# A padded copy of the decays in memory, a third buffer for query results, and weight loads spread over the tokens of a recurrent scan

## The chip, the cores and the metric

The kernel runs on one core of a Trainium2 chip, in one launch. Its time is the device time of that core in microseconds (us), the median of several executions. The engines are named as the profile names them: PE (TensorE, with PEld for its weight loads), DVE (VectorE), ACT (ScalarE), POOL (GpSimd) and SP (SyncE, which here only issues DMAs and waits). DMAs that SP issues go into a queue (SPq) that the 16 DMA engines of the core work off.

## What is computed

A small vision model on 32 images of 96 x 96 pixels: patches become tokens (36 patches and two class tokens, T = 38 for each image, 256 numbers each), then a recurrent cell runs over the tokens, then attention and a mixture of experts follow. The part that matters here is the recurrent cell: eight heads of 32 numbers, each with a state S of 32 x 32, updated once a token.

```python
def step(S, inp):
    k, v, q, beta = inp
    kn = k / (jnp.linalg.norm(k, axis=-1, keepdims=True) + 1e-06)
    retrieved = jnp.einsum('bhij,bhj->bhi', S, kn)
    delta = v - retrieved
    S = jnp.tanh(beta[..., None] * S + delta[..., None] * kn[..., None, :])
    Sq = jnp.einsum('bhij,bhj->bhi', S, q)
    out = Sq * jax.nn.silu(Sq)
    return (S, out)
S_final, outs = jax.lax.scan(step, S0, (k_all, v_all, q_all, beta_all))
cell_out = outs.transpose(1, 0, 2, 3).reshape(b, t, h * n)
y = jnp.einsum('btm,dm->btd', cell_out, W_out)
```

Here `beta` is a sigmoid (the decay of the state), and the batch `b` is the 32 images.

## The kernel before

The program is a row of stages with a barrier between them: `front_stage` (patch projection, norms, keys, queries, values and decays), `scan_stage` (the recurrence), then the output of the cell, rotary projections, attention, the router, the experts and the sum of their results. Nothing of a later stage runs before the scan has ended, apart from DMAs that the scan itself issues.

**Tiles.** Tokens lie in tiles of 128 rows: 4 tokens (STEPS) of 32 images, 10 tiles (NT), the last with two tokens. The front stage makes one tile after the other. The decays of a tile go to DRAM with `store_beta` (L94 to L98), since the scan needs them in another layout: the tensor `beta_rows` (L1536) has for each tile, each of 4 groups of images (B4) and each of 4 copies (COPIES) four rows, one a token, of 8 x 256 numbers (8 KB). So the rows of one token lie 4 rows, 32 KB, apart from group to group and from copy to copy.

**The scan's data.** The state of all images is held in two halves, `state0` and `state1`, of 128 partitions x 1024 numbers. For each token `load_beta` (L88 to L91) reads the 16 rows of the token and writes each to 8 partitions, 128 partitions of 8 KB, 1 MB in all, into one of four buffers (AHEAD = 4). `load_values` (L83) reads the token's values.

**One token** (t), for each half a in turn: PE computes the retrieved values from state and keys (`retrieved`, L611), DVE masks them (L592), PE forms the update (`update`, L629); POOL multiplies state and decays into `new_state` (L551); DVE subtracts the update from that product (L597); ACT takes the tanh back into the state (`tanh`, L558). With the new state PE also computes the results of the queries (`outs`, L619), which ACT copies from PSUM into `o_buf` (`out`, L567 to L572). ACT's order in a token is: tanh of half 0, copy of the next token's turned keys (L564), copy of the query results of the token before, tanh of half 1.

**The picks.** When the four tokens of a tile are in `o_buf`, eight DMAs (`pick`, L511, one a head, 16 KB each) carry them into `o_all`, where the rows lie as the next stage needs them. `o_buf` holds two tiles: the copy at the first token of tile i waits until the picks of tile i - 2 have landed (L570, L571). The picks of a tile are issued two a token by `quarter` (L515).

**SP's order in the scan** (L507 to L542): first the loads of 12 weights of later stages (`later`), then values and decays of tokens 2 and 3 (those of tokens 0 and 1 were loaded in the front stage); then for each token t the values and decays of token t + 3, which wait until PE and POOL have used up the buffer that they go to (L524, L528), and two picks.

```python
for t, src, arrived in later:
    sp.dma_start(t[:], d[src]).then_inc(arrived, 16)
for t in range(2, AHEAD):
    ahead(t)
for t in range(T):
    if 1 <= t and t + AHEAD - 1 < T:
        ahead(t + AHEAD - 1)
    if t > STEPS:
        quarter(*divmod(t - STEPS - 1, STEPS))
```

Of the kernel before, what the change touches and what calls it, by code (L numbers as in the profile page):

```python
# [6 lines left out]
ACT = mybir.ActivationFunctionType  # L7
AX = mybir.AxisListType
F32 = mybir.dt.float32
# [3 lines left out]
P = 128  # L13
# [3 lines left out]
E = 256  # L17
# [6 lines left out]
NH_CELL, NCELL = 8, 32  # L24
B4 = P // NCELL
B8 = IMAGES // B4
# [8 lines left out]
NT = -(-TOKENS // P)  # L35
STEPS = P // IMAGES
# [3 lines left out]
COPIES = 4  # L40
# [42 lines left out]
def load_values(sp, v_rows, vrow, t, s, row_in):  # L83

    sp.dma_start(vrow[s][:], v_rows[t // STEPS, :, t % STEPS].rearrange("n b a e -> n (b a) e")).then_inc(row_in[s], 16)


def load_beta(sp, beta_rows, beta, t, s, beta_in):  # L88

    rows = beta_rows[t // STEPS, :, :, t % STEPS].rearrange("n c (a f) -> (n c) a f", a=1)  # L90
    sp.dma_start(beta[s][:], rows.broadcast_to([B4 * COPIES, NCELL // COPIES, B8 * E])).then_inc(beta_in[s], 16)  # L91


def store_beta(sp, beta_rows, vb, i, b_out):  # L94

    for n in range(B4):
        rows = vb[IMAGES * n:IMAGES * (n + 1)].rearrange("q (c e) -> q c e", c=1).broadcast_to([IMAGES, COPIES, E])
        sp.dma_start(beta_rows[i, n].rearrange("c s (b e) -> (s b) c e", e=E), rows).then_inc(b_out, 16)  # L98


def front_stage(nc, d, ps, h_all, ident, later, kbd, qbd, v_rows, beta_rows, vrow, beta, S, zeroed, row_in,
# [10 lines left out]
    with Mem(nc, "front") as m:  # L112
# [29 lines left out]
        def _(sp):  # L142
# [9 lines left out]
            def store(i):  # L152
                s = i % V
                sp.wait_ge(b_ready, i + 1)
                store_beta(sp, beta_rows, vb[:, s], i, b_out[s])
                sp.wait_ge(p2_ready, i + 1)
                sp.dma_start(v_rows[i].rearrange("n s b a e -> (n s b) (a e)"),
                             parts[:, s].rearrange("p a e -> p (a e)")).then_inc(v_out[s], 16)
# [315 lines left out]
def scan_stage(nc, d, ps, kbd, qbd, v_rows, beta_rows, o_all, vrow, beta, S, ident, const, const_in,  # L474
# [9 lines left out]
    HALF = B8 // 2  # L484
    W = NH_CELL * NCELL
    U, R, O, KT = 0, 4, 6, 7
    with Mem(nc, "scan") as m:
        sel, mask = const
        Tb = [m.sb(f"new_state{a}", [P, HALF * W]) for a in range(2)]
        D = [m.sb(f"delta{a}", [P, W]) for a in range(2)]  # L490
        kts = m.sb("keys_turned", [P, 2, 2, P])
        obuf = m.sb("o_buf", [P, 2, STEPS, 2, W])
        beta = beta + [m.sb(f"beta{s}", [P, B8 * E]) for s in range(2, AHEAD)]
        vrow = vrow + [m.sb(f"v_row{s}", [VROWS, E], BF16) for s in range(2, AHEAD)]
        row_in, beta_in = (sems + [m.sem(f"{n}{s}") for s in range(2, AHEAD)] for n, sems in (
# [3 lines left out]
        o_done, o_out, kt_done, kt_out = (m.sem(n) for n in ("o_done", "o_out", "kt_done", "kt_out"))  # L499
# [5 lines left out]

        @block.sync
        def _(sp):  # L507
            for t, src, arrived in later:
                sp.dma_start(t[:], d[src]).then_inc(arrived, 16)

            def pick(i, h):  # L511
                sp.dma_start(o_all[:, i, NCELL * h:NCELL * (h + 1)],
                             obuf[h::NH_CELL, i % 2, :, :, NCELL * h:NCELL * (h + 1)]).then_inc(o_in[i], 16)

            def quarter(i, s):  # L515
                if s == 0:
                    sp.wait_ge(o_out, STEPS * (i + 1))
                for h in range(2 * s, 2 * s + 2):
                    pick(i, h)

            def ahead(t):
                if t >= AHEAD:
                    for a in range(2):
                        sp.wait_ge(v_done[a], t + 1 - AHEAD)  # L524
                load_values(sp, v_rows, vrow, t, t % AHEAD, row_in)
                if t >= AHEAD:
                    for a in range(2):
                        sp.wait_ge(t_ready[a], t + 1 - AHEAD)  # L528
                load_beta(sp, beta_rows, beta, t, t % AHEAD, beta_in)

            for t in range(2, AHEAD):
                ahead(t)
            for t in range(T):
                if 1 <= t and t + AHEAD - 1 < T:
                    ahead(t + AHEAD - 1)
                if t > STEPS:
                    quarter(*divmod(t - STEPS - 1, STEPS))
            for t in range(T, STEPS * NT + 1):
                quarter(*divmod(t - STEPS - 1, STEPS))
            sp.wait_ge(o_out, T)  # L540
            for h in range(NH_CELL):
                pick(NT - 1, h)  # L542
# [11 lines left out]
        @block.scalar  # L554
        def _(act):
            def tanh(a, t):
                act.wait_ge(a_ready[a], t + 1)
                act.activation(S[a][:], Tb[a][:], ACT.Tanh).then_inc(s_ready[a], 1)  # L558

            def keys(t):  # L560
                act.wait_ge(kt_done, t + 1)
                if t >= 2:
                    act.wait_ge(u_done[1], t - 1)
                act.activation(kts[:, t % 2].rearrange("q a n -> q (a n)"), ps[:, KT, 0:2 * P], ACT.Copy  # L564
                               ).then_inc(kt_out, 1)

            def out(t):  # L567
                act.wait_ge(o_done, 2 * t + 2)
                i, s = t // STEPS, t % STEPS
                if s == 0 and i >= 2:  # L570
                    act.wait_ge(o_in[i - 2], 16 * NH_CELL)  # L571
                act.activation(obuf[:, i % 2, s].rearrange("q a m -> q (a m)"), ps[:, O, :], ACT.Copy).then_inc(o_out, 1)  # L572

            keys(0)
            for t in range(T):
                tanh(0, t)
                if t + 1 < T:
                    keys(t + 1)
                if t >= 1:
                    out(t - 1)  # L580
                tanh(1, t)
            out(T - 1)
# [950 lines left out]

def build(nc, d, out):
    v_rows = nc.dram_tensor("v_rows", (NT, B4, STEPS, B8, PARTS, E), BF16).ap()
    beta_rows = nc.dram_tensor("beta_rows", (NT, B4, COPIES, STEPS, B8 * E), F32).ap()  # L1536
    x_slots = nc.dram_tensor("x_slots", (SLOTS, E), F32).ap()
    y_slots = nc.dram_tensor("y_slots", (SLOTS, E), F32).ap()
    with nc.psum_tensor("ps", [P, 8, 512], F32) as ps, Mem(nc) as m:
# [5 lines left out]
        with Mem(nc) as rows:  # L1545
            o_all = xh_all
            o_in = [rows.sem(f"o_in{i}") for i in range(NT)]
# [137 lines left out]
```

## Time and profile before

| | |
|---|---|
| median of 3 runs | 862.89 us (858.49 to 865.75) |
| profiled execution | 861.71 us, its span 859.9 us |
| the scan's DMA issues begin | 112.36 us |
| first work of the next stage | 342.19 us |
| POOL busy over the span | 357.6 us (42%), of it 179.2 us the 76 products of L551 |
| DMA packets | 96.27 MB, mean 112 GB/s |

The profile is of one execution. Times within it count from the span's start; what the profile doesn't see of an execution is the difference of 861.71 and 859.9 us. A row of the timeline gives start, duration, engine, line, operation, out<-in and in brackets the idle time ahead of it with what ended that; consecutive instructions of one line are merged (x2). A row of the waits gives who waited for whom, total us, times, and the longest. DMA share is the mean busy share of the 16 DMA engines, and a landing is the time from a DMA's issue to the arrival of its last byte.

### The profile page before, as it was taken

How to read it: one execution, taken by the hardware profiler on the slowest of the kernel's cores; microseconds unless marked ns; L12 is line 12 of the kernel's file. 1: busy time of each engine (PE TensorE's matmuls, PEld its weight loads, DVE VectorE, ACT ScalarE, POOL GpSimd, SP SyncE). 2: the span in 40 equal slices, each digit the busy share in tenths (PEclk: the TensorE clock that was granted, in tenths of full speed). 3: DMA queues.
4: the chain of work that ended last, by engine and by line, in shares of the span. 5: the costliest groups of instructions: out<-in, count | busy, mean ns of one | idle time of the engine just before them, and what ended most of it. 6: DMA issues, size and time to landing. Idle time of an engine off the chain costs nothing. (4 is left out here: it accounts for less than half of the span.)

```text
span 859.9 us, 13404 instructions
## 1 busy us (share of the span) xinstructions
PE 647.9 (75%) x4580; PEld 410.9 (48%) x4581; DVE 359.9 (42%) x743; ACT 290.4 (34%) x603; POOL 357.6 (42%) x338
## 2 busy tenths in 40 slices
PE   5987667768887874869588885601999999999930
PEld 4654323323333331647377774501666676666620
DVE  2677745536565643534477663530111111111113
ACT  1434524435555544630154552200222222222200
POOL 3577658859898973003666630054000000000035
PEclk9999969979999987769799998555999999999975
DMA  8364389969998951400000001992010101010014
GB/s 292 101 174 129 101 215 218 216 162 223 209 214 202 220 143 19 166 0 1 15 2 1 0 0 59 417 415 81 19 37 24 37 24 37 24 37 24 25 61 135
DMA packets 52547, 96.27 MB, mean 112 GB/s; under 512 B 17400, under 2 KB 40984, under 8 KB 47512
## 3 DMA queue, kind: packets, MB, share of 16 engines
q1 hardware_dynamic: 50584, 90.46, 38.5%
q0 software_dynamic: 1920, 5.25, 1.9%
q8 instruction: 26, 0.43, 0.2%
q14 instruction: 17, 0.14, 0.1%
HBM read 76.15 MB, written 18.22 MB: 110 GB/s over the span
## 5 line engine op out<-in xcount | busy, mean ns | idle before, releaser
L551 POOL TENSOR_TENSOR new_state<-beta,state 128x1024 f32<-128x1024 f32 x76 | 179.2, 2365 | 43.2 <-ACT state L558 27.1
L597 DVE TENSOR_TENSOR new_state<-new_state,ps 128x1024 f32<-128x1024 f32 x76 | 92.8, 1221 | 95.6 <-PE ps L629 70.3
L558 ACT ACTIVATE state<-new_state 128x1024 f32<-128x1024 f32 x76 | 80.3, 1057 | 96.2 <-DVE new_state L597 96.2
L1512 POOL DMA_INDIRECT y_rows<-y_slots,slot_hi x10 | 10.0, 1002 | 240.0 <-PEq L58 237.2
L1470 DVE TENSOR_TENSOR hidden<-ps,gate 128x352 f32<-128x352 f32 x52 | 27.3, 525 | 165.6 <-ACT gate L1454 165.6
L629 PE MATMUL ps<-delta,keys_turned 32*128 32x256 f32 x608 | 59.1, 458 | 29.4 <-DVE delta L592 29.2
L1414 PE MATMUL ps<-expert_wd,hiddenT 128*128 (+1 forms) x312 | 76.8, 388 | 1.0 <-ACT hiddenT L1447 1.0
L1401 PE MATMUL ps<-expert_wg,xT_tile 128*128 x208 | 71.5, 467 | 0.6 <-ACT xT_tile L1438 0.6
L1401 PE MATMUL ps<-expert_wu,xT_tile 128*128 x208 | 70.9, 464 | 0.0
L619 PE MATMUL ps<-state,queries_by_group 128*32 128x256 f32 x608 | 51.5, 413 | 17.2 <-ACT o_buf L572 16.0
L1414 PEld LDWEIGHTS ps<-expert_wd,hiddenT 128*128 128x128 f32 (+1 forms) x312 | 55.1, 189 | 15.5 <-issue 9.9
L629 PEld LDWEIGHTS ps<-delta,keys_turned 32*128 32x128 f32 x608 | 27.5, 197 | 67.2 <-issue 67.2
L1454 ACT ACTIVATE gate<-ps 128x352 f32<-128x352 f32 x52 | 24.1, 464 | 90.3 <-PE ps L1401 90.3
L611 PE MATMUL ps<-state,keys_by_group 128*32 128x256 f32 x608 | 52.5, 419 | 0.0
L1401 PEld LDWEIGHTS ps<-expert_wu,xT_tile 128*128 128x128 f32 x208 | 40.1, 193 | 22.6 <-issue 1.0
L974 POOL TENSOR_TENSOR k_masked<-k_rot,head_mask_t 128x304 f32<-128x304 f32 x64 | 50.8, 824 | 0.0
L1401 PEld LDWEIGHTS ps<-expert_wg,xT_tile 128*128 128x128 f32 x208 | 38.0, 193 | 18.1 <-issue 1.9
L1445 ACT ACTIVATE hiddenT<-ps 128x640 f32<-128x640 f32 x26 | 18.3, 704 | 79.0 <-PE ps L1392 79.0
L1379 PE MATMUL ps<-ident,x_tile 128*128 128x128 f32 x52 | 10.2, 279 | 38.6 <-DMA x_tile<-x_slots 38.6
L619 PEld LDWEIGHTS ps<-state,queries_by_group 128*32 128x32 f32 x608 | 17.4, 116 | 41.6 <-ACT o_buf L572 29.6
L1171 POOL DMA_INDIRECT x_slots<-xh_all,slot_hi x10 | 10.0, 1000 | 65.6 <-DVE slot_lo L1311 62.8
L198 PE MATMUL ps<-tok_w,tok_x 128*128 128x256 f32 x120 | 31.7, 422 | 6.4 <-DMA tok_w<-in_tok_W 6.4
(203 smaller groups left out, 1094.4 us busy)
## 6 DMA issues: line engine op xcount, KB each, us to landing
beta<-beta_rows SPq DMA_DIRECT2D x38, 1024.0 KB, 11.6
expert_wd<-in_wd SPq DMA_DIRECT2D x1, 6144.0 KB, 33.4
expert_wg<-in_wg SPq DMA_DIRECT2D x8, 704.0 KB
expert_wu<-in_wu SPq DMA_DIRECT2D x8, 704.0 KB
beta_rows<-betas SPq DMA_DIRECT2D x40, 128.0 KB, 2.2
tok_x<-in_xT SPq DMA_DIRECT2D x10, 384.0 KB, 4.3
x_slots<-empty_slot SPq DMA_DIRECT2D x1, 3328.0 KB, 11.8
x_tile<-x_slots SPq DMA_DIRECT2D x26, 128.0 KB, 2.1
```

What stands on the lines that cost most here:

```text
L198: mm = pe.matmul(ps[:, XW + i % 2, 0:E], x[:, i % RING, c, :], w[:, c, :], start=(c == 0), stop=(c == DC - 1))
L551: pool.tensor_tensor(Tb[a][:], beta[t % AHEAD][:, HALF * W * a:HALF * W * (a + 1)], S[a][:], ALU.mult).then_inc(t_ready[a], 1)
L558: act.activation(S[a][:], Tb[a][:], ACT.Tanh).then_inc(s_ready[a], 1)
L597: dve.tensor_tensor(tb, tb, ps[:, U:U + HALF, W * a:W * a + W], ALU.subtract).then_inc(a_ready[a], 1)
L611: mm = pe.matmul(ps[32 * b:32 * b + 32, R + a, 0:W], columns(kbd, t, HALF * a + b), S[a][:, W * b:W * b + W], start=False, stop=True)
L619: mm = pe.matmul(ps[32 * b:32 * b + 32, O, W * a:W * a + W], columns(qbd, t, HALF * a + b), S[a][:, W * b:W * b + W], start=True, stop=True)
L629: mm = pe.matmul(ps[:, U + b, W * a:W * a + W], kts[rows, t % 2, a, :], D[a][rows, :], start=True, stop=True)
L974: mul = pool.tensor_tensor(km[:, s, c, k], keys.broadcast_to([P, HG, T]), mask.broadcast_to([P, HG, T]), ALU.mult)
L1401: mm = pe.matmul(ps[:, bank + k, 0:HALF], xT[:, s, i * P:(i + 1) * P], w[:, ds(e, 1), i, k * HALF:(k + 1) * HALF].rearrange("q a n -> q (a ...
L1414: mm = pe.matmul(ps[:, Y, 0:E], hT[0:w, 1 - s, j, :], wd[0:w, ds(e, 1), j, :].rearrange("q a n -> q (a n)"), start=(j == 0), stop=(j == FULL))
L1454: act.activation(g[:, s, k * HALF:(k + 1) * HALF], ps[:, G + k, 0:HALF], ACT.Silu).then_inc(g_ready, 1)
L1470: dve.tensor_tensor(h[:, s, k * HALF:(k + 1) * HALF], ps[:, U + k, 0:HALF], g[:, s, k * HALF:(k + 1) * HALF], ALU.mult).then_inc(h_ready, 1)
```

## The change

Three edits.

One: `beta_rows` gets STEPS + 1 rows for each copy instead of STEPS. The fifth row is never written or read. The rows of one token now lie 40 KB apart.

Two: `o_buf` holds three tiles (KEEP = 3) instead of two, and the copy at the first token of tile i waits for the picks of tile i - 3.

Three: the 12 weight loads leave the head of SP's queue. One is issued for each of tokens 0 to 11, after that token's decays and ahead of its picks.

```diff
-        sp.dma_start(beta_rows[i, n].rearrange("c s (b e) -> (s b) c e", e=E), rows).then_inc(b_out, 16)
+        sp.dma_start(beta_rows[i, n, :, 0:STEPS].rearrange("c s (b e) -> (s b) c e", e=E), rows).then_inc(b_out, 16)
...
+    KEEP = 3
...
-        obuf = m.sb("o_buf", [P, 2, STEPS, 2, W])
+        obuf = m.sb("o_buf", [P, KEEP, STEPS, 2, W])
...
-            for t, src, arrived in later:
-                sp.dma_start(t[:], d[src]).then_inc(arrived, 16)
+            def weights(i):
+                if i < len(later):
+                    t, src, arrived = later[i]
+                    sp.dma_start(t[:], d[src]).then_inc(arrived, 16)
...
-                             obuf[h::NH_CELL, i % 2, :, :, NCELL * h:NCELL * (h + 1)]).then_inc(o_in[i], 16)
+                             obuf[h::NH_CELL, i % KEEP, :, :, NCELL * h:NCELL * (h + 1)]).then_inc(o_in[i], 16)
...
+                weights(t)
                 if t > STEPS:
...
-                if s == 0 and i >= 2:
-                    act.wait_ge(o_in[i - 2], 16 * NH_CELL)
-                act.activation(obuf[:, i % 2, s].rearrange("q a m -> q (a m)"), ps[:, O, :], ACT.Copy).then_inc(o_out, 1)
+                if s == 0 and i >= KEEP:
+                    act.wait_ge(o_in[i - KEEP], 16 * NH_CELL)
+                act.activation(obuf[:, i % KEEP, s].rearrange("q a m -> q (a m)"), ps[:, O, :], ACT.Copy).then_inc(o_out, 1)
...
-    beta_rows = nc.dram_tensor("beta_rows", (NT, B4, COPIES, STEPS, B8 * E), F32).ap()
+    beta_rows = nc.dram_tensor("beta_rows", (NT, B4, COPIES, STEPS + 1, B8 * E), F32).ap()
```

SP's queue at the scan's start before the change (L509 the weights, L85 the values, L91 the decays; the first two pairs are those of tokens 2 and 3):

```order
L506 UNCONDITIONAL_BRANCH [waits barrier_Pool_Activation_PE_DVE_SP_release]
L509 DMA W_out_t<-in_W_out 128x512
L509 DMA g_t<-in_g 128x2
L509 DMA wq_t<-in_wq 128x512
...
L509 DMA head_mask_t<-in_head_mask 128x8
L85 DMA v_row<-v_rows 96x1x256
L91 DMA beta<-beta_rows 128x1x2048
L85 DMA v_row<-v_rows 96x1x256
L91 DMA beta<-beta_rows 128x1x2048
L85 DMA v_row<-v_rows 96x1x256 [waits scan_v_done1,scan_v_done0]
```

The same place after it (L513 the weights):

```order
L508 UNCONDITIONAL_BRANCH [waits barrier_Pool_Activation_PE_DVE_SP_release]
L85 DMA v_row<-v_rows 96x1x256
L91 DMA beta<-beta_rows 128x1x2048
L85 DMA v_row<-v_rows 96x1x256
L91 DMA beta<-beta_rows 128x1x2048
L513 DMA W_out_t<-in_W_out 128x512
L85 DMA v_row<-v_rows 96x1x256 [waits scan_v_done1,scan_v_done0]
L91 DMA beta<-beta_rows 128x1x2048 [waits scan_t_ready1,scan_t_ready0]
L513 DMA g_t<-in_g 128x2
```

The decays of tokens 2 and 3 moved past twelve weight loads, and each of those now stands behind the decays of a token.

ACT around the first copy that waits for picks, before the change (token 8, the first of tile 2; L572 is the copy, L558 the tanh of a half):

```order
L558 ACTIVATE state<-new_state 128x1024 [waits scan_a_ready0]
L564 ACTIVATE keys_turned<-ps 128x256 [waits scan_u_done1,scan_kt_done]
L572 ACTIVATE o_buf<-ps 128x512 [waits core_o_in0,scan_o_done]
L558 ACTIVATE state<-new_state 128x1024 [waits scan_a_ready1]
L558 ACTIVATE state<-new_state 128x1024 [waits scan_a_ready0]
```

After it, the first such copy (L577) is that of token 12, the first of tile 3:

```order
L563 ACTIVATE state<-new_state 128x1024 [waits scan_a_ready0]
L569 ACTIVATE keys_turned<-ps 128x256 [waits scan_u_done1,scan_kt_done]
L577 ACTIVATE o_buf<-ps 128x512 [waits core_o_in0,scan_o_done]
L563 ACTIVATE state<-new_state 128x1024 [waits scan_a_ready1]
L563 ACTIVATE state<-new_state 128x1024 [waits scan_a_ready0]
```

The wait for the picks of tile 0 (`o_in0`) moved from token 8's copy to token 12's; behind it on ACT stands the tanh of half 1.

## Rows read from the trace of the kernel before

**Rows 1.** Waits in the scan, 112 to 341 us: who waited, total us, times, longest

```profile
POOL new_state L551 <- ACT state L558: 27.1, 34, 4.8
...
ACT o_buf L572 <- DMA xh_all<-o_buf: 15.0, 6, 6.3
POOL new_state L551 <- DMA beta<-beta_rows: 12.0, 9, 3.2
```

**Rows 2.** Timeline of one token: start us, us, engine, line, idle before

```profile
206.24 4.73 POOL L551 TENSOR_TENSOR new_state<-beta,state 128x1024 f32<-128x1024 f32 x2 [0.19 <-ACT state L558]
...
208.70 1.22 DVE L597 TENSOR_TENSOR new_state<-new_state,ps 128x1024 f32<-128x1024 f32 x1 [0.93 <-PE ps L629]
...
209.95 1.06 ACT L558 ACTIVATE state<-new_state 128x1024 f32<-128x1024 f32 x1 [1.43 <-DVE new_state L597]
...
211.15 2.38 POOL L551 TENSOR_TENSOR new_state<-beta,state 128x1024 f32<-128x1024 f32 x1 [0.19 <-ACT state L558]
```

**Rows 3.** Timeline of POOL in the scan: tokens 3, 8, 10 and 37

```profile
133.76 4.68 POOL L551 TENSOR_TENSOR new_state<-beta,state 128x1024 f32<-128x1024 f32 x2 [1.01 <-DMA beta<-beta_rows]
...
163.33 4.68 POOL L551 TENSOR_TENSOR new_state<-beta,state 128x1024 f32<-128x1024 f32 x2 [1.21 <-DMA beta<-beta_rows]
...
181.43 2.35 POOL L551 TENSOR_TENSOR new_state<-beta,state 128x1024 f32<-128x1024 f32 x1 [4.78 <-ACT state L558]
...
326.48 4.73 POOL L551 TENSOR_TENSOR new_state<-beta,state 128x1024 f32<-128x1024 f32 x2 [0.20 <-ACT state L558]
```

**Rows 4.** DMA issues of the program: out<-in, times, KB each, median us to landing

```profile
beta<-beta_rows SPq DMA_DIRECT2D x38, 1024.0 KB, 11.6
...
v_row<-v_rows SPq DMA_DIRECT2D x38, 48.0 KB
...
xh_all<-o_buf SPq DMA_DIRECT2D x80, 16.0 KB, 6.9
...
W_out_t<-in_W_out SPq DMA_DIRECT2D x1, 256.0 KB, 2.6
```

**Rows 5.** Windows of the scan and of the experts' weight loads (last: clock, DMA share, GB/s)

```profile
125.00:155.00 30.00, 23.23 (x272) 9.63 (x264) 15.35 (x20) 14.13 (x20) 22.08 (x10) 0.94 1.03 219
...
545.00:560.00 15.00, 8.59 (x43) 8.28 (x41) 6.80 (x54) 3.86 (x8) 0.00 (x0) 0.50 1.02 415
```

**Rows 6.** Decay loads (L91): issues at 118.7, at 126 to 165, and at 306.5 us

```profile
L91 SPq DMA_DIRECT2D beta<-beta_rows x1: 561/561/561, 118.7 to 118.7; - x1
...
DMA to landing us min/median/max: 9.3/9.3/9.3
...
L91 SPq DMA_DIRECT2D beta<-beta_rows x6: 544/551/1027, 132.8 to 163.0; - x6
...
DMA to landing us min/median/max: 15.9/18.3/18.9
...
L91 SPq DMA_DIRECT2D beta<-beta_rows x1: 556/556/556, 306.5 to 306.5; - x1
...
DMA to landing us min/median/max: 10.4/10.4/10.4
```

**Rows 7.** Timeline of SP's issues at the scan's start

```profile
112.36 0.35 SPq L509 DMA_DIRECT2D W_out_t<-in_W_out  x1
...
117.51 0.47 SPq L509 DMA_DIRECT2D head_mask_t<-in_head_mask  x1
118.03 0.68 SPq L85 DMA_DIRECT2D v_row<-v_rows  x1
118.74 0.56 SPq L91 DMA_DIRECT2D beta<-beta_rows  x1
```

**Rows 8.** Timeline of ACT: the two tanh of token 1

```profile
124.76 1.06 ACT L558 ACTIVATE state<-new_state 128x1024 f32<-128x1024 f32 x1 [2.31 <-DVE new_state L597]
...
127.82 1.06 ACT L558 ACTIVATE state<-new_state 128x1024 f32<-128x1024 f32 x1 [1.25 <-DVE new_state L597]
```

**Rows 9.** SP's waits over the program

```profile
SPq L528 <- POOL new_state L551: 78.0, 29, 5.3
```

## Prediction

> **What bounds the kernel now.** I read the waits of the stretch from 112 to 341 us first, because all edits but one act there: it is the recurrent scan, 38 tokens one after the other. GpSimd's product of state and decays (L551) stands still for 27.1 us until a tanh of ScalarE and for 12.0 us until a load of decays; ScalarE's copy of query results (L572) waits 15.0 us for picks that empty its buffer [rows 1]. Then I read the timeline to see what one token costs without such waits. In [rows 2] GpSimd's first half runs from 206.24 for half of 4.73 us, VectorE's subtraction follows at 208.70, ScalarE's tanh at 209.95, and the next token's product starts at 211.15. That loop, 2.37 + 1.22 + 1.06 us and the hand-offs, closes in 4.91 us, and GpSimd's two halves fill 4.73 us of it. So 4.92 us a token is the floor of this scan, and no edit touches it.
>
> Against the floor stands the GpSimd timeline [rows 3]. Token 3 starts at 133.76, the last token (x2 at 326.48) ends at 326.48 + 4.73 = 331.21: 197.4 us for 35 tokens, 5.64 each. From 133.76 to 163.33 there are five tokens of 5.91 us, each started by a landing of decays. The row at 181.43 waits 4.78 us for a tanh, but that tanh stood behind the copy that waited for picks, for 6.3 us at the longest [rows 1]. So two kinds of stall alternate: the transfers are late, or ScalarE is.
>
> Both come from the DMA queues. A token moves 1024 KB of decays, 48 KB of values and two picks of 16 KB [rows 4], 1104 KB or 1.13 MB. In 4.92 us that is 230 GB/s. The engines were full in 125 to 155 us (share 1.03) and moved 219 GB/s [rows 5]: 5.16 us a token by bytes alone. Six loads issued between 126 and 165 us took 15.9 to 18.9 us to land [rows 6], three queued behind each other.
>
> **Part one: the free row.** Each of the 16 rows of 8 KB that a load reads (4 groups of images, 4 copies), eight times each, started 32 KB after the one before; now 40 KB. Packets, bytes and issue cost are the same, and the store writes the same pieces at other addresses, so the only thing it can move is the rate of these loads. No row of the trace shows these rows at another distance. Bounds: below, nothing changes and 219 GB/s stays; above, the same 16 engines, as full, move the experts' weights from 545 to 560 us at 415 GB/s [rows 5], so neither engines nor queue hold the loads at half. A loss, with 40 KB worse than 32, no row excludes and none suggests; I leave it to the slow end of the rivals. What decides is a threshold, not the exact rate: the load must come down from 5.91 to 4.92 us a token, a factor 1.20, 263 GB/s. That is a fifth of the way from 219 to 415. Of the two ends I take "above the threshold": the low rate belongs to this one source pattern, and the edit changes that pattern alone.
>
> The Trainium skill speaks against it. DMA: Bandwidth & Descriptors, section "Latency and other measured facts", has loads at a row pitch of 512 KiB at 207 GB/s in each direction, of 2 MiB at 164 and of 4 MiB at 103, and says a few KiB of padding brings the last back to full. 32 KB lies far under the smallest pitch listed, which lost next to nothing, so by that page the free row would give nothing and the sum would be that of the first rival. The trace does show a rate cut to half, which the page's figures for so small a pitch don't explain; no run here shows what the padding does.
>
> **Part two: weights one a token.** Before, twelve weight loads stand in SP's queue from 112.36 to 118.03, ahead of the decays of token 2 [rows 7]. Now the values and decays of tokens 2 and 3 go first: 118.74 - 118.03 + 112.36 = 113.07 us, 5.67 earlier. The load of token 2 took 9.3 us [rows 6], so it lands by 122.4 at the latest, where the product can't start before the tanh of token 1, ending at 124.76 + 1.06, plus 0.14 of hand-off [rows 8]: 125.96. The second half follows the tanh at 127.82, so starts 129.02 and ends 131.36, and token 3 starts at 131.4 instead of 133.76. Gain 2.4 us. The weights' issues (5.67 / 12, 0.47 us each) now lie after the decays of their token and ahead of its picks. SP has room for them: it waits 78.0 us for products before it may issue decays [rows 9], and the picks have the slack of part three; without both, 12 x 0.47 = 5.7 us would come back. Seven of the twelve have 256 KB [rows 4]; in those tokens the queues must move 1.39 MB in 4.92 us, 283 GB/s. Between 263 and 283 GB/s some tokens would wait 0.4 us each, 3 us in all. The weights are read only after the scan, so their later landing costs nothing.
>
> **Part three: results kept for three tiles.** The copy at a tile's first token waits for the picks of the tile three back instead of two. Four tokens more are 4 x 4.92 = 19.7 us of slack against a longest wait of 6.3 us [rows 1]: the 15.0 us go, and with them the tanh and products behind them. The copies and picks themselves stay. What is late next is the loads: the stalls were the time in which transfers caught up. So this part is worth its full price only if part one is.
>
> **The sum.** Token 3 at 131.4, 35 tokens of 4.92 us are 172.2, end of the last product at 303.6 against 331.21: 27.6 us. What follows (last picks, the later stages) starts after the scan and shifts along with it. The profiled execution took 861.7 us (span 859.9): 834.1. It lies 1.2 us under the median of the runs, 862.9, so I forecast 835.
>
> **Rivals.** A: the free row does nothing. Then loads run back to back from token 2 (lands 122.4) with 7 x 256 KB, 1.84 MB or 8.4 us at 219 GB/s, in between: token 37 lands at 130.8 + 35p and the last product ends 4.9 later, where p is the time of a token's transfers. By bytes p is 5.16. Landings over the whole scan, from 118.7 + 9.3 = 128.0 to 306.5 + 10.4 = 316.9, give 188.9 / 35 = 5.40 [rows 6], with stalls in which nothing was asked for. Five tokens in a row had 5.91. With 5.16 the product ends at 316.3, 14.9 us early: 848. With 5.40, 856; with 5.6 at 331.7: 863. For it: the page above, and the even 219 GB/s. Against it: 415 GB/s elsewhere.
>
> B, the other side: the free row does nothing and the loads settle at 5.91 us. Before, ScalarE's stalls broke that state after ten tokens; with three tiles kept nothing does. Then the end is 135.7 + 35 x 5.91 = 342.6, 11.4 us late: 874. It breaks even at p = 5.59 and is slower by over 1% from 5.83. For it: five tokens at that pace without drift. Against it: by bytes the engines could do 5.16, so some engines run ahead of others, and with the four buffers taken they must stop and leave room to the late ones.
>
> C: the free row helps by less than the factor: p between 4.92 and 5.40, 836 to 856; in its middle, 5.15, 848.
>
> **How the numbers follow.** The forecast 0.48: one threshold, a fifth of the way. A 0.28, C 0.12, B 0.12. Within A a quarter lies under 854 (p under 5.34), and the rest is within 1%, about what a measurement of this kernel can tell from no change. Faster by over 1%: 0.48 + 0.12 + 0.07 = 0.67; within 1%: 0.21; slower by over 1%: B, 0.12. The forecast alone spans 831 to 842 (weights waiting, a cold start like before's). The range runs on through C and most of A, p up to 5.67, 866, and leaves out B and A's end.
>
> **What would show it.** If I am right: decays land in 8 us or less; the wait of L551 for decays is under 2 us in all, that of L572 for picks is gone; product starts stand 4.92 us apart from token 3 on; the DMA share in the scan falls well under 1 at about 230 GB/s. If A or B: L551 waits for decays through the whole scan, shares stay at 1, landings near 18 us, and L572 waits no more. The decays of token 2 must be issued within 1 us of the scan's start in every case. I am wrong about part three if L572 still waits, and about the floor if products stand apart by more than 4.92 us with no wait for a load.

## The result and the profile after

The changed kernel takes 854.02 us (median of 20 runs, 851.04 to 860.79) against 860.81 us for the kernel before (20 runs, 855.25 to 868.96): a ratio of 0.994, 95% interval 0.9918 to 0.9962. By the ratio it is 0.6% faster and by the medians 6.8 us (the ratios of this document are not quotients of medians), where 26 to 28 us were forecast. The profiled execution of after took 860.79 us (span 859.0) and is the slowest of its 20, so the stage of the change is read in it, and the total from the medians.

The waits in the scan, 112 to 341 us (who waited for what: total us, times, longest):

```profile
POOL new_state L556 <- DMA beta<-beta_rows: 25.0, 23, 2.5
...
PEld ps L611 <- DMA v_row<-v_rows: 14.7, 16, 2.5
...
POOL new_state L556 <- ACT state L563: 7.5, 15, 2.0
```

Against [rows 1] the wait for a tanh fell from 27.1 to 7.5 us, and no row is left of ACT's copy (L577 now) waiting for picks. The wait for decays rose from 12.0 to 25.0 us, and PE's wait for values, in the same queue, stands at 14.7 us (2.6 before). The stalls changed their name more than they went. The row of the product on the profile's page (busy us, mean ns, then idle us before it):

```profile
L556 POOL TENSOR_TENSOR new_state<-beta,state 128x1024 f32<-128x1024 f32 x76 | 178.6, 2364 | 36.2 <-DMA beta<-beta_rows 25.0
```

POOL's timeline (start us, us, idle before) shows where this begins:

```profile
129.01 7.23 POOL L556 TENSOR_TENSOR new_state<-beta,state 128x1024 f32<-128x1024 f32 x3 [0.51 <-ACT state L563]
...
141.36 4.73 POOL L556 TENSOR_TENSOR new_state<-beta,state 128x1024 f32<-128x1024 f32 x2 [0.19 <-ACT state L563]
147.60 4.67 POOL L556 TENSOR_TENSOR new_state<-beta,state 128x1024 f32<-128x1024 f32 x2 [1.51 <-DMA beta<-beta_rows]
154.47 4.66 POOL L556 TENSOR_TENSOR new_state<-beta,state 128x1024 f32<-128x1024 f32 x2 [2.20 <-DMA beta<-beta_rows]
...
173.11 4.67 POOL L556 TENSOR_TENSOR new_state<-beta,state 128x1024 f32<-128x1024 f32 x2 [1.41 <-DMA beta<-beta_rows]
...
318.99 4.73 POOL L556 TENSOR_TENSOR new_state<-beta,state 128x1024 f32<-128x1024 f32 x2 [0.20 <-ACT state L563]
```

The first row holds the second half of token 2 and both halves of token 3, so token 3 starts at 129.01 + 7.23 / 3 = 131.4. Tokens 3 to 5 run at the floor of 4.92 us out of buffers that are full; from token 6, at 147.60, the loads set the pace. The last product ends at 323.72 against 331.21 [rows 3]: 7.5 us earlier. From 131.4 that is 5.49 us a token, instead of 5.64.

The windows of after (last three numbers: granted clock, DMA share, GB/s) and its DMA issues (times, KB each, median us to landing):

```profile
125.00:155.00 30.00, 24.67 (x305) 10.23 (x297) 17.54 (x23) 17.16 (x24) 24.18 (x12) 1.00 1.03 221
...
200.00:240.00 40.00, 31.30 (x389) 13.10 (x381) 22.86 (x30) 21.17 (x30) 34.62 (x15) 1.00 0.96 212
...
440.00:520.00 80.00, 68.74 (x797) 55.87 (x795) 48.34 (x85) 35.06 (x73) 36.25 (x58) 0.92 0.00 0
```

```profile
beta<-beta_rows SPq DMA_DIRECT2D x38, 1024.0 KB, 16.0
...
wq_t<-in_wq SPq DMA_DIRECT2D x1, 256.0 KB, 15.5
```

The engines are as full as in [rows 5] and move the same: 221 GB/s for 219. Loads land in 16.0 us (median) instead of 11.6 [rows 4], since they now stand queued all through the scan.

**Why this execution shows less than the medians.** The first expert load tells when the attention stage is over. SP's timeline of before, then of after:

```profile
532.73 0.33 SPq L1163 DMA_DIRECT2D expert_wg<-in_wg  x1
```

```profile
531.10 0.33 SPq L1168 DMA_DIRECT2D expert_wg<-in_wg  x1
```

Of the 7.5 us only 1.6 are left there. The rest went in the attention stage, which reads and moves what it did before. The granted clock of 440 to 520 us is 0.92 here (above), and in before's trace 1.00. In another profiled execution of the same changed kernel (the fifth run below) the clock is 1.00 and the load is issued at 525.10. Before's window, then that of the fifth run:

```profile
440.00:520.00 80.00, 68.13 (x889) 56.81 (x886) 52.87 (x92) 39.16 (x81) 41.56 (x66) 1.00 0.00 0
```

```profile
440.00:520.00 80.00, 68.74 (x827) 57.43 (x826) 51.02 (x91) 35.26 (x73) 36.44 (x58) 1.00 0.00 0
```

So that loss belongs to the execution and not to the change; the gain of the medians, 6.8 us, is close to the scan's 7.5.

### The profile page after: what moved, and what is told of

It is laid out like the page before. It is cut to its first block and busy times, and to the rows that moved or that the text cites. A ratio compares the mean times of both kernels' runs of the same rounds, so it can differ in the third digit from the quotient of the medians.

```text
span 859.0 us, 13403 instructions
## 1 busy us (share of the span) xinstructions
PE 645.4 (75%) x4580; PEld 412.5 (48%) x4581; DVE 361.1 (42%) x743; ACT 289.7 (34%) x603; POOL 356.4 (41%) x338
## 5 line engine op out<-in xcount | busy, mean ns | idle before, releaser
L634 PE MATMUL ps<-delta,keys_turned 32*128 32x256 f32 x608 | 56.3, 437 | 35.8 <-DVE delta L597 35.3
L616 PE MATMUL ps<-state,keys_by_group 128*32 128x256 f32 x608 | 50.7, 406 | 0.0
L624 PE MATMUL ps<-state,queries_by_group 128*32 128x256 f32 x608 | 48.9, 394 | 1.8 <-ACT state L563 1.2
L597 DVE TENSOR_TENSOR delta<-ps,same_head 128x256 f32<-128x256 f32 x76 | 31.8, 419 | 7.4 <-PE ps L616 7.1
```

The lines of the kernel that those rows point to most:

```text
L597: dve.tensor_tensor(blocks(D[a][:]), blocks(ps[:, R + a, 0:W]), mask[:].rearrange("q (h i) -> q h i", i=1).broadcast_to([P, NH_CELL, NCELL ...
L616: mm = pe.matmul(ps[32 * b:32 * b + 32, R + a, 0:W], columns(kbd, t, HALF * a + b), S[a][:, W * b:W * b + W], start=False, stop=True)
L624: mm = pe.matmul(ps[32 * b:32 * b + 32, O, W * a:W * a + W], columns(qbd, t, HALF * a + b), S[a][:, W * b:W * b + W], start=True, stop=True)
L634: mm = pe.matmul(ps[:, U + b, W * a:W * a + W], kts[rows, t % 2, a, :], D[a][rows, :], start=True, stop=True)
```

## The experiments

Times are medians; ratios are to the kernel before on the same chip, with 95% intervals. Chips differ: the kernel before took 858.46 us (median) beside e1 to e4, 860.47 beside e5 to e8 and 866.70 beside e9 to e12. "The scan ends" is the end of the last product of state and decays: 331.2 before, 323.7 after, 303.6 in the forecast.

### What sets the rate of the loads

Three theories stood first: that the distance of the rows in memory still is the trouble, that it is the repeated reading of a row, and that it is the way in which a load is cut up. **e1_rows128** leaves the store as it is and reads as many bytes from the experts' weights: 128 different rows, one for each partition, in sequence. This version, like e2, e7 and e12, leaves out the right decays: the scan computes with other numbers.

```diff
...
-    rows = beta_rows[t // STEPS, :, :, t % STEPS].rearrange("n c (a f) -> (n c) a f", a=1)
-    sp.dma_start(beta[s][:], rows.broadcast_to([B4 * COPIES, NCELL // COPIES, B8 * E])).then_inc(beta_in[s], 16)
+    flat = WEIGHTS.rearrange("x p c h -> (x p c h)")
+    at = t % STEPS * P * B8 * E
+    sp.dma_start(beta[s][:], flat[at:at + P * B8 * E].rearrange("(p f) -> p f", p=P)).then_inc(beta_in[s], 16)
...
+    WEIGHTS = d["wg"]
...
```

> The kernel after the change, with one thing else: each load of decays reads 128 different rows of 8 KB, one after the other in memory, out of the experts' weights instead of the decays (so the decays in the scan are other numbers). Bytes, packets, destination and waits are the same. Theory 1 (the loads run at 219 GB/s because the same 16 rows are read eight times each, by several engines at once): about 400 GB/s, a load lands in 5 to 7 us, the product no longer waits for decays, products 4.92 us apart from token 3 on, scan 20 us shorter than after the change, 834 to 838 us in all. Theory 2 (the way the transfer is split, 16 rows of 8 copies, makes engines collide where they write): fast as well, since the split goes too. Theory 3 (rows that start at multiples of 8 KB collide in memory, whichever rows they are): still about 220 GB/s, 853 to 857 us.

It took 832.54 us (2 runs, 832.38 and 832.70), ratio 0.9676 (0.9575 to 0.9776). Its waits, windows, DMA issues and POOL's timeline:

```profile
POOL new_state L560 <- ACT state L567: 11.0, 38, 2.0
```

```profile
125.00:155.00 30.00, 25.86 (x320) 10.68 (x312) 19.12 (x26) 17.48 (x25) 28.54 (x13) 1.00 0.78 260
...
200.00:240.00 40.00, 34.27 (x421) 14.33 (x417) 24.90 (x32) 23.21 (x34) 37.97 (x17) 1.00 0.71 228
```

```profile
beta<-in_wg SPq DMA_DIRECT2D x38, 1024.0 KB, 5.0
```

```profile
299.46 4.74 POOL L560 TENSOR_TENSOR new_state<-beta,state 128x1024 f32<-128x1024 f32 x2 [0.19 <-ACT state L567]
```

No wait for decays is left, the share is 0.71 at the 228 GB/s that the floor asks for (230 by the forecast), and the scan ends at 304.2. That is the forecast's scan and the forecast's time, reached by another load. So the floor, the part of the queue and what follows the scan were right, and all that was missing was the rate.

**e2_rows16x8** reads different rows too, but in 16 groups of 8 with a free row between the groups, which is the shape of the changed load without its repeats.

```diff
...
+    gap = (NCELL // COPIES + 1) * B8 * E
+    at = t % STEPS * B4 * COPIES * gap
+    rows = flat[at:at + B4 * COPIES * gap].rearrange("(r k f) -> r k f", r=B4 * COPIES, f=B8 * E)
+    sp.dma_start(beta[s][:], rows[:, 0:NCELL // COPIES]).then_inc(beta_in[s], 16)
...
```

> As e1, out of the experts' weights too, but in the form of the decay loads: 16 groups of 8 rows, here 8 different rows in each group with one row left free between groups, so that the transfer is split as the loads of the kernel are. Theory 1 (same rows read eight times): fast, about 400 GB/s, 834 to 838 us. Theory 2 (the split in 16 x 8): as after the change, 220 GB/s, products wait for decays 25 us, 853 to 857 us. Theory 3: as theory 2. With e1 fast and this one slow it is the split, with both fast the repeated rows.

858.11 us (8 runs), ratio 0.9981 (0.993 to 1.0033). A wait and a window of it:

```profile
POOL new_state L562 <- DMA beta<-in_wg: 28.4, 28, 2.6
```

```profile
200.00:240.00 40.00, 30.71 (x373) 12.90 (x373) 22.46 (x31) 21.36 (x31) 34.18 (x15) 1.00 0.96 214
```

No row is read twice, and the rate is the low one. Repeated reading is out as the cause of the low rate.

**e3_copies8** is the changed kernel with 8 copies in place of 4: a load then reads 32 rows, each for 4 partitions, and a store writes 256 KB in place of 128.

```diff
-COPIES = 4
+COPIES = 8
```

> The kernel after the change with 8 copies of the decays in memory instead of 4: 32 rows, each read 4 times; the stores of the front stage write 256 KB instead of 128 KB each, which lie beside other work there. Theory 1: fewer engines at a row, so a rate between 220 and 400 GB/s; at 265 or above the scan reaches its floor: 834 to 842 us. Theory 2 (split): 32 x 4 collides as 16 x 8 does, 852 to 858 us. Theory 3: 852 to 858 us.

836.14 us (4 runs, 834.77 to 846.36), ratio 0.9757 (0.9658 to 0.9856). Its window, its DMA issues and the first and last product:

```profile
200.00:240.00 40.00, 34.26 (x422) 14.37 (x419) 24.90 (x32) 23.07 (x33) 38.05 (x18) 1.00 0.70 229
```

```profile
beta<-beta_rows SPq DMA_DIRECT2D x38, 1024.0 KB, 5.6
```

```profile
115.85 4.66 POOL L556 TENSOR_TENSOR new_state<-beta,state 128x1024 f32<-128x1024 f32 x2 [7.04 <-POOLq L58]
...
301.93 4.74 POOL L556 TENSOR_TENSOR new_state<-beta,state 128x1024 f32<-128x1024 f32 x2 [0.20 <-ACT state L563]
```

Loads land in 5.6 us instead of 16.0, each row still being read four times. The scan starts later (115.85; after: 112.55), behind a longer wait at the barrier; the last stores are twice as large, which would account for it. It ends at 306.7. The median is 22 us under that of the kernel before on its chip; by the ratios this version can't be told from e8 and e11 below, which leave nothing out either.

**e7_rows32x4** is e2 with 32 groups of 4 rows in place of 16 of 8, again different rows with a free row between the groups.

```diff
...
+    k = 4
+    gap = (k + 1) * B8 * E
+    at = t % STEPS * (P // k) * gap
+    rows = flat[at:at + P // k * gap].rearrange("(r k f) -> r k f", r=P // k, f=B8 * E)
+    sp.dma_start(beta[s][:], rows[:, 0:k]).then_inc(beta_in[s], 16)
...
```

> As e2, different rows out of the experts' weights, each row read once, but in 32 groups of 4 rows with a row left free between groups, instead of 16 groups of 8. Theory 2 (the split in 16 groups of 8 neighbouring partitions is what halves the rate): fast, landings of 5 to 6 us, 831 to 836 us, as e1. Theory 2b (any split of a load in groups with gaps halves it, and the 8 copies were faster because each row was read half as often): slow as e2, 852 to 858 us.

837.77 us (2 runs, 834.52 and 841.02), ratio 0.9727 (0.9652 to 0.9802). A window:

```profile
200.00:240.00 40.00, 34.25 (x420) 14.46 (x424) 24.88 (x32) 23.21 (x33) 38.10 (x17) 1.00 0.71 230
```

e2 and e7 differ in the grouping, and with it in the distance from group to group (72 and 40 KB): share 0.96 at 214 GB/s with 16 groups of 8, 0.71 at 230 GB/s with 32 of 4. The pair of after and e3 says the same of the kernel's own rows. The distance isn't what decides: at 40 KB after is slow and e3 and e7 are fast, and at 32 KB the kernel before and e4 are slow and e8 and e11 are fast (e4, e8 and e11 below). The grouping decides.

**e12_two_halves** asks what is scarce. It reads e1's 128 rows, but as two DMAs for 64 partitions each, one behind the other, so that, as far as the queue is worked off in order, all that is in flight at a time goes to one half of the partitions.

```diff
...
+    for half in range(2):
+        sp.dma_start(beta[s][64 * half:64 * half + 64], rows[64 * half:64 * half + 64]).then_inc(beta_in[s], 16)
...
-                pool.wait_ge(beta_in[t % AHEAD], 16 * (t // AHEAD + 1))
+                pool.wait_ge(beta_in[t % AHEAD], 32 * (t // AHEAD + 1))
...
```

> As e1 (128 different rows in sequence, out of the experts' weights), but each load as two DMAs of 64 partitions each, one behind the other. Theory 'eight neighbouring partitions for an engine are what halves the rate': here no engine has more than four neighbours in a DMA, so fast, 831 to 836 us, a load in 5 to 6 us. Theory 'the 16 engines reach only half of the ways into the partitions at a time, here since all are in one half of the partitions': about 220 GB/s, landings of 14 us or more, products wait for decays, 850 to 860 us.

884.29 us (2 runs, 882.78 and 885.79), ratio 1.0217 (1.0162 to 1.0272). Its windows:

```profile
125.00:155.00 30.00, 22.02 (x263) 9.07 (x260) 15.89 (x21) 15.43 (x22) 24.17 (x11) 0.97 1.04 207
...
200.00:240.00 40.00, 27.78 (x341) 11.54 (x337) 20.04 (x26) 18.42 (x27) 28.40 (x13) 1.00 0.98 194
```

The same rows and bytes as e1, the engines full, and 194 to 207 GB/s. So a low rate can come from how a load is laid over the destination, with nothing changed in memory. The smaller size of each DMA, 512 KB, is an unlikely cause: the experts' loads of 704 KB ran in the window of 415 GB/s.

The traces have the time of every packet too. From 130 to 300 us one of 8 KB took 309 ns (median) in e1, e3, e7, e8 and e11, 571 to 596 ns in before, after and the other runs with 16 groups, and 621 ns in e12. So the slow loads are slow packet by packet, at about half the rate. That the load of 16 groups is slow for the same reason as e12, engines that meet at a part of the ways into the partitions, fits this but is an inference: no row shows which engine writes which partition.

### What the free row is worth

**e4_no_free_row** and **e6_no_free_row_again** are the changed kernel without the free row, on two chips. **e5_changed_again** is the changed kernel once more beside e6.

```diff
-        sp.dma_start(beta_rows[i, n, :, 0:STEPS].rearrange("c s (b e) -> (s b) c e", e=E), rows).then_inc(b_out, 16)
+        sp.dma_start(beta_rows[i, n].rearrange("c s (b e) -> (s b) c e", e=E), rows).then_inc(b_out, 16)
...
-    beta_rows = nc.dram_tensor("beta_rows", (NT, B4, COPIES, STEPS + 1, B8 * E), F32).ap()
+    beta_rows = nc.dram_tensor("beta_rows", (NT, B4, COPIES, STEPS, B8 * E), F32).ap()
```

> The kernel after the change without the free row: three buffers for results and the weights one a token stay. If the free row does nothing (rates of 218 to 222 GB/s before and after say so): 852 to 856 us, the same landings of 15 to 17 us. If it does a little: 1 to 4 us slower than after the change.

> The kernel after the change itself, beside the next run on the same chip, to see what the free row is worth alone. Theory 'free row does nothing': within 2 us of the next run. Theory 'a little': 3 to 4 us faster than the next run, since the wait of the products for decays was 25.0 us with it and 29.8 us without in the two profiles at hand.

> The kernel after the change without the free row, five rounds. Nothing: same as e5 within 2 us. A little: 3 to 4 us slower than e5.

e4: 859.31 us (10 runs), ratio 1.0004 (0.9954 to 1.0053). e5: 854.61 us (12 runs), 0.9924 (0.9888 to 0.9961). e6: 857.78 us (12 runs), 0.9976 (0.9939 to 1.0014). The waits of e6:

```profile
POOL new_state L556 <- DMA beta<-beta_rows: 30.8, 27, 3.0
```

e4 has 29.8 us in that row, after and e5 25.0 each. The last products of e4 and e6 end at 327.5 and 328.7, those of after and e5 at 323.7 and 324.2. So the free row brings 3.8 to 4.5 us at the scan's end (3.5 and 5.8 counted from the first product), and 3.2 us between the medians of e5 and e6, whose intervals overlap. Two profiled executions on each side agree, while two executions of like code can lie 1.9 us apart in the scan (before and e9, below): a small gain is likely, its size is not settled. It is no step over a threshold: a token takes 5.62 us in e4 (130.81 to 327.47 for 35) and 5.49 in after, 0.13 of the 0.70 us that lie between e4 and the floor.

**e11_8copies_no_free_row** is e3 without the free row, to see what it is worth where loads aren't late.

```diff
-COPIES = 4
+COPIES = 8
...
-    beta_rows = nc.dram_tensor("beta_rows", (NT, B4, COPIES, STEPS + 1, B8 * E), F32).ap()
+    beta_rows = nc.dram_tensor("beta_rows", (NT, B4, COPIES, STEPS, B8 * E), F32).ap()
```

> The kernel after the change with 8 copies and without the free row. If the free row's 3 us come from transfers that are late, it is worth nothing where transfers are not late: 834 to 839 us, as e3.

844.94 us (4 runs, 843.52 to 846.47), ratio 0.9762 (0.9721 to 0.9803); its scan starts at 116.69 and ends at 307.7, e3's at 115.85 and 306.7. e3's takes 190.8 us and e11's 191.0: the free row brings nothing here. The ratios of e3 and e11 are alike too, though the medians are 9 us apart, on chips where the kernel before is 8 us apart as well. From POOL's first rotary product, ahead of attention, to the first expert load e3's profiled execution took 148.5 us (357.56 to 506.02) and e11's 156.7 (358.47 to 515.17), with a granted clock of 0.95 and 0.84 from 400 to 420 us. That is the same kind of difference as between after and e5, and e3 has a run of 846.36 as well; how often which comes isn't settled by four runs each.

### What the other two parts are worth

**e8_8copies_only** is the kernel before with 8 copies and none of the change's three edits.

```diff
-COPIES = 4
+COPIES = 8
```

> The kernel before the change with 8 copies of the decays instead of 4 and nothing else: no free row, two tiles of results, the weights first. If the loads' rate is the whole cause, transfers run at 230 GB/s with engines to spare, picks land in 3 us, so the copies of results don't wait for them with two tiles either: 836 to 841 us, only the 2 to 5 us of the late decays of token 2 behind the weights are lost against e3's 836. If the third buffer is needed in its own right: 850 us or more, with L572 waiting for picks over 5 us in all.

843.24 us (4 runs, 834.96 to 844.37), ratio 0.9763 (0.9696 to 0.9829). POOL's last product:

```profile
302.53 4.73 POOL L551 TENSOR_TENSOR new_state<-beta,state 128x1024 f32<-128x1024 f32 x2 [0.19 <-ACT state L558]
```

It ends at 307.3, 0.6 us behind e3, and there is no wait of ACT for picks with two tiles kept. So with fast loads all three edits together are worth about 1 us in the scan (0.6 at its end, 1.1 counted from the first product): ACT's waits for picks come with the slow loads ahead of the picks in the queue. Picks land in 4.6 us here (median), in 6.9 before [rows 4].

**e9_third_buffer_only** is the kernel before with results kept for three tiles.

```diff
+    KEEP = 3
...
-        obuf = m.sb("o_buf", [P, 2, STEPS, 2, W])
+        obuf = m.sb("o_buf", [P, KEEP, STEPS, 2, W])
...
-                if s == 0 and i >= 2:
-                    act.wait_ge(o_in[i - 2], 16 * NH_CELL)
+                if s == 0 and i >= KEEP:
+                    act.wait_ge(o_in[i - KEEP], 16 * NH_CELL)
...
```

> The kernel before the change with the third buffer for results and nothing else. Theory 'the loads set the pace and the waits for picks only hid it': L572 waits for picks no more (15.0 us before), but products wait for decays 25 to 32 us instead of 12, and the time stays within 3 us of before. Theory 'the waits for picks cost their full price': 12 to 19 us faster than before.

859.33 us (10 runs), ratio 0.9929 (0.9902 to 0.9956); the kernel before took 866.70 on this chip. Its wait for decays, last product and window:

```profile
POOL new_state L552 <- DMA beta<-beta_rows: 27.1, 31, 2.3
```

```profile
318.11 4.73 POOL L552 TENSOR_TENSOR new_state<-beta,state 128x1024 f32<-128x1024 f32 x2 [0.21 <-ACT state L559]
```

```profile
112.00:165.00 53.00, 41.75 (x447) 17.15 (x447) 26.69 (x34) 22.87 (x32) 41.03 (x18) 0.87 0.97 229
```

The scan ends at 322.8, 8.4 us early: the third buffer alone gains about what the whole change does, between what the two theories expected. Of the 8.4 us, 1.9 stand at token 8 already (161.44 for 163.33), before the first copy that could wait for picks; up to there both kernels do the same, and why this execution moved 229 GB/s in the window and before's 220 (its row stands below) isn't known.

Where the gain lies is told by the last load of decays, issued at 302.92 in e9 and at 303.50 in after, each with its landing:

```profile
L91 SPq DMA_DIRECT2D beta<-beta_rows x1: 567/567/567, 302.9 to 302.9; - x1
...
DMA to landing us min/median/max: 12.2/12.2/12.2
```

```profile
L91 SPq DMA_DIRECT2D beta<-beta_rows x1: 557/557/557, 303.5 to 303.5; - x1
...
DMA to landing us min/median/max: 12.8/12.8/12.8
```

It lands at 315.1 in e9 and at 316.9 in before [rows 6]: 1.8 us apart, about as at token 8. The pair of e10 and e4 differs by the third buffer too, and there it is 1.1 us at token 8 and 1.2 at the last landing. So the third buffer made the loads no faster in between: ACT's stalls in the middle of the scan cost nothing in the end, as the loads set the pace across them. What it saves stands behind the last landing, where before still has one stall of ACT and no load left to wait for:

```profile
311.67 2.35 POOL L551 TENSOR_TENSOR new_state<-beta,state 128x1024 f32<-128x1024 f32 x1 [2.65 <-ACT state L558]
```

From the last landing to the end of the scan before takes 14.3 us and e9 7.7.

**e10_weights_only** is the kernel before with the weights loaded one a token.

```diff
-            for t, src, arrived in later:
-                sp.dma_start(t[:], d[src]).then_inc(arrived, 16)
+            def weights(i):
+                if i < len(later):
+                    t, src, arrived = later[i]
+                    sp.dma_start(t[:], d[src]).then_inc(arrived, 16)
...
+                weights(t)
```

> The kernel before the change with the weights one a token and nothing else. Theory 'the loads set the pace': the decays of token 2 land in time (2 to 3 us at the start), but the 1.84 MB of weights then lie between later loads, so the gain is given back by token 12: within 3 us of before. Theory 'late start': 2 to 5 us faster.

867.37 us (10 runs), ratio 1.0024 (0.9995 to 1.0053). Its waits, last product and window, and that window in the kernel before:

```profile
ACT o_buf L575 <- DMA xh_all<-o_buf: 18.7, 4, 8.3
```

```profile
330.40 4.72 POOL L554 TENSOR_TENSOR new_state<-beta,state 128x1024 f32<-128x1024 f32 x2 [0.20 <-ACT state L561]
```

```profile
112.00:165.00 53.00, 41.41 (x428) 17.07 (x428) 25.86 (x33) 22.87 (x32) 39.91 (x17) 0.84 0.96 205
```

```profile
112.00:165.00 53.00, 41.93 (x431) 17.33 (x431) 25.61 (x33) 22.89 (x32) 39.09 (x17) 0.84 0.97 220
```

No gain: the scan ends at 335.1, 3.9 us late, and the last load lands at 321.2, 4.2 us late. The windows agree with that. In the first 53 us the queue moved 205 GB/s with the weights spread and 220 with the weights first, 0.8 MB less, which is 3.6 us of loads at 219 GB/s. In the other runs of slow loads with the weights spread, after, e2 and e4 to e6, that window has 206 to 210 GB/s. Loaded first and alone, a weight of 256 KB landed in 2.6 to 4.5 us in the kernel before; spread behind slow loads one takes 13.0 to 17.1 in after. Token 2's decays came earlier, as meant, and the weights' bytes were then moved at the slow loads' rate.

So each edit acts in one place. The weights make the last load land later, by 4.2 us alone and by 4.8 and 5.6 with the third buffer (e4 and e6 against e9); the free row makes it land earlier, by 3.7 and 4.2 (after against e4, e5 against e6); the third buffer takes 6.5 us from what follows it (14.0 and 14.3 us with two tiles kept, 7.4 to 7.9 with three). Together the last landing moves from 316.9 to 316.3 and the rest from 14.3 to 7.4: 0.6 and 6.9 of the 7.5 us.

## Why the prediction was wrong, point by point

**Right: what bounds the kernel.** The floor of 4.92 us a token is confirmed by e1, where tokens 3 to 37 run from 131.34 to 304.20, 4.94 us each, with no load waited for. That late transfers and ACT's stalls are two sides of one thing is what e8 shows: with fast loads both go.

**Wrong: part one, the free row.** The step that failed is "the low rate belongs to this one source pattern, and the edit changes that pattern alone". The low rate doesn't belong to these rows of the source (e2 reads others and is as slow) but to the cutting into 16 groups for 8 partitions each, as e2, e7 and e3 show, and the edit left that as it was: it changed distances in memory only. A token came from 5.62 us (e4) to 5.49, not to 4.92. In the sum that is the term of 35 tokens of 4.92 us: it was 172.2 us, and 192.3 were measured, 20 of the 27.6 us forecast. The two ends of the bounds, 219 and 415 GB/s, were proper, but "above the threshold" was chosen because a fifth of the way looked little. No row had a load of another shape in the same place from which to choose. The nearest were the experts' weights at 415 GB/s, which were taken as showing only that engines and queue are free: their loads have another shape, one row for each of 128 partitions.

The Trainium skill spoke against this step: by DMA: Bandwidth & Descriptors, section "Latency and other measured facts", so small a distance between rows would cost next to nothing and the free row would give nothing; its figures are for copies between tensors in memory, not for loads like these. The runs agree to within the 3.8 to 4.5 us of the free row at the scan's end.

**Right and wrong: part two, the weights.** The decays of token 2 are issued at 113.26 (forecast 113.07), and token 3 starts at 131.4, as worked out. SP's timeline of after:

```profile
112.53 0.68 SPq L85 DMA_DIRECT2D v_row<-v_rows  x1
113.26 0.56 SPq L91 DMA_DIRECT2D beta<-beta_rows  x1
```

But a lead of 2.4 us at token 3 is a gain only where the floor sets the pace behind it. POOL's timeline of before has tokens 6 and 10:

```profile
151.64 4.66 POOL L551 TENSOR_TENSOR new_state<-beta,state 128x1024 f32<-128x1024 f32 x2 [1.21 <-DMA beta<-beta_rows]
...
174.31 2.34 POOL L551 TENSOR_TENSOR new_state<-beta,state 128x1024 f32<-128x1024 f32 x1 [1.16 <-DMA beta<-beta_rows]
```

After runs tokens 3 to 5 at the floor and leads by 4.0 us at token 6 (147.60); then it waits for loads, with weights between them, and at token 10 (173.11) 1.2 us are left. In the end spreading the weights cost 3.9 us (e10). The term of +0.4 us for each of seven tokens was sized for loads above the threshold, so for the case that did not come.

**Right: part three, the third buffer.** The 15.0 us of L572 are gone, the loads are what is late next, and "worth its full price only if part one is" holds: of the 15.0 us some 6.5 came back, those of the last stall, behind the last landing. The stalls before it cost nothing, as the prediction's "the time in which transfers caught up" has it.

**The rivals.** A comes nearest, by its own sum. Its end at 135.7 + 35p and the measured 323.7 give p = 5.37, between its bounds by bytes (5.16) and over the whole scan (5.40); with 5.40 it said 856 us, and 854.0 was measured. That it came so near is in part luck: with 5.40 its last load lands at 319.8 and the scan ends 4.9 us later, and measured were 316.3 and 7.4. It was given 0.28. Its condition, a free row that does nothing, is not quite met: without the free row the same sum gives 5.48 (e4) and 5.51 (e6). That it priced the weights at the low rate fits e10's window. B's mechanism did not come: with nothing to break the state of five tokens at 5.91 us, after runs tokens 6 to 9 at 6.4 us each (147.60 to 173.11), with weights in the queue between the decays, and then 27 tokens from token 10 on at 5.40 (173.11 to 318.99). C, given 0.12, asked for a free row that helps by part of the factor, which is likely the case to a small degree; the measured p lies at the slow end of its span. Its lower end, 836 us, doesn't come out of the sum that the rivals share, which gives 840 at p = 4.92.

**The signs named beforehand** told the outcome: POOL waiting for decays through the scan, shares near 1, late landings (near 18 us were named, 16.0 is the median) and no wait of the copy for picks were listed for A or B.

## What to carry to other kernels

When a transfer runs at half the rate of another on the same engines, compare how the two are cut up (how many pieces, how many partitions a piece fills) before the addresses; a one-line change of the grouping tells it, here 16 x 8 against 32 x 4, and was worth 2.4% alone (e8) where the change was worth 0.6%. A stall that alternates with late transfers may be made by them: look at when the last transfer lands with and without the stall. Here that hardly moved, and only the stall behind it was worth removing. And small loads that left the head of the queue were moved here at the rate of the loads that they were then queued behind.

## What the runs showed of the hardware

**The grouping of a load sets its rate.** 1 MB in 16 groups for 8 partitions each keeps the 16 engines all but full (shares 0.92 to 1.04 in the windows of 125 to 155 and 200 to 240 us) at 205 to 232 GB/s; in 32 groups of 4, or as 128 rows, the same bytes take a share of 0.69 to 0.71 at 228 to 230 GB/s from 200 to 240 us, and land in 5.0 to 5.6 us instead of 16. Two loads for 64 partitions each move 194 to 207 GB/s. A packet of 8 KB takes 309 ns in the fast loads and 571 to 621 in the slow ones (medians).

The Trainium skill, SBUF — State Buffer, section "Door 1: The DMA port swizzle (why `[64,N]` ≈ `[32,N]`)", has partitions reached through 16 ports, of which those of partitions 0 to 63 cover only 8, with 196 GB/s measured at 1 MiB. e12's 194 to 207 GB/s agrees. That 16 groups of 8 also reach half of the ports at a time would fit their rate, but no run here shows it.

The Trainium skill, DMA: Bandwidth & Descriptors, section "Rules for kernel authors", advises to put a dimension that is a multiple of 16 outermost, ideally the 128 partitions, so that all engines take part. The load of 16 groups has such a dimension, the engines are all but full, and it runs at two thirds of the rate of 32 groups: 212 GB/s at a share of 0.96 against 230 at 0.71, which would be 221 and 324 for a full share (an estimate, in proportion). Here a multiple of 16 isn't enough, by the measurement; the 128 rows of e1, the page's ideal, are among the fast loads.

**A later stage's clock differs between executions of one kernel.** The stretch from POOL's first rotary product to the first expert load took 148.5 to 149.0 us (before, e1, e3 to e5, e7, e9, e10), 152 to 154 (e2, e6, e8, e12) or 157 (after, e11). After and e5 are the same kernel: 156.9 and 148.9 us, with a granted clock of 0.92 and 1.00 from 440 to 520 us. A change of some 7 us can be hidden or doubled by that in a single profiled execution.
